# Sums and gated products of an attention stage move from VectorE to GpSimd, and a PSUM copy from ScalarE to VectorE

## The chip, the cores and the metric

The kernel runs on one core of a Trainium2 chip. The metric is the device time of one execution in microseconds. Names of engines: PE is TensorE, DVE is VectorE, ACT is ScalarE, POOL is GpSimd, SP is SyncE, which here only issues transfers.

## The reference

Two layers over 1024 tokens of 256 features (4 batches of 256). In each, with `xn = layernorm(x)`: `x = x + s * silu(f)`, where `s` is an attention of `xn` and `f` a mixture of experts of `xn`. What the diff touches is the end of layer zero:

- `f`: 16 experts, 4 of them for each token; a token's result is the weighted sum of its four experts' rows plus a bias term.
- `s`: causal softmax attention with 16 heads of 16 features, then a projection by `Wo`.
- `silu(f) = f * sigmoid(f)`, computed as `0.5 * f * (1 + tanh(f / 2))`.

Layer one then takes the layernorm of the new `x` (attention with a linear kernel, 32 experts). All arithmetic named here is in fp32.

## The kernel before

Layer zero's experts come first, its attention after them; layer one follows. Each engine has one instruction queue, written out in order, and queues meet only at semaphores.

**The expert rows come back during the attention.** The experts' weighted rows lie in DRAM, sorted by expert. In `gather_back` POOL issues 8 indirect transfers for each batch: two 128-token tiles, four rows each. Rows 0 and 2 of a token go to `fsum`, rows 1 and 3 to `fsum2`; most of them are added on landing, and `fsum2` holds the bias term beforehand. The second round on a tile waits until the first has landed (`s_four`). After the last batch POOL computes a power for the rows' scale (L621), three times, and then gathers for layer one.

**The attention is a schedule of steps.** `run_pairs` walks u over steps; a stage `(lag, every, work)` runs its item (u - lag) / every at step u, in the order of the list, and one with `ONCE` runs a single time, at step `lag`. An item of lag 0 is a pair of heads (32 pairs, 8 a batch). PE: `scores`, `turn_probs`, `turn_rows`, `project0`, `turn_back`, `attend`. DVE: `smallest` (the masked minimum of negated scores), `probs_turned` (copies of turned probabilities), `scale_rows`. ACT: `probs` (exponentials) and copies out of PSUM. Half a batch's attended rows are scaled, turned (`turn_rows`, PSUM bank 7), copied to `oTs` (`turned0`) and, at steps 13, 21, 29 and 37, projected into bank 7 (`project0`), which needs two such copies.

**The end of a batch before the change,** b = 0 to 3: DVE adds `fsum2` to `fsum` (`row_sums`, L1685, steps 12, 20, 28 and 33), ACT takes `tanh(f / 2)` (`gate_tanh`, L816, steps 13, 21, 29, 34), DVE forms `(1 + tanh) * f` (`gate0`, L1690), then `0.5 * that * projection` (`residual`, L1696, steps 13, 21, 29, 37), adds it to `x` (`add_residual`, L1702, two steps later) and takes row statistics (`row_stats`, L1707, four steps after `residual`). `turned0` stands on ACT (L812), at steps 8, 12, 16, ... 36. From the statistics come mean and scale of layer one's rows: `row_moments`, POOL's power, `rows_ahead` (L1722); for rows of batches 0 and 1 at steps 30 and 32, of batch 2 at 33 and 34, of batch 3 after the last step.

SP's transfers of layer one's expert weights wait for PE's progress in `attend` (`s_pv`); the shared expert's weights wait for `s_sum` too.

The waits on which the order around the change rests (`ge` waits only where the value is over zero):

```python
def project0(tt): ...  pe.wait_ge(s_oTr, b * 2 + 2)
def turn_back(m, j): ...  pe.wait_ge(s_oTr, m) ... pe.wait_ge(s_s, m // 2)
def gate_tanh(b, j): ac.wait_ge(s_sum, b + 1)
def row_stats(b, j): ve.wait_ge(s_x1, b + 1)
```

Of the kernel before, what the change touches and what calls it, by code (L numbers as in the profile page):

```python
# [22 lines left out]
BATCH, SEQ = 4, 256  # L23
# [51 lines left out]
def build_program(nc, x, consts, wqkv0, wo0, wr0, rb0, gub0, dnb0, gu0, dn0,  # L75
# [4 lines left out]
    with ctx:  # L80
# [3 lines left out]
        def sem(name):  # L84
            return ctx.enter_context(nc.semaphore(name))
# [46 lines left out]
        xr = sb("xr", [P, NTT, D])  # L132
# [186 lines left out]
        L = [Layer(0), Layer(1)]  # L319
# [5 lines left out]
            "wo_done", "s_read", "half_tanh", "gated"))  # L325
        s_four = [sem(f"four_rows_{j}") for j in range(4)]
        s_sum = sem("rows_summed")
        s_heads = [sem(f"heads_placed_{a}") for a in range(2)]
        s_x1 = sem("x1_ready")
        s_x1n = sem("x1_stats")  # L330
# [11 lines left out]
        def ge(eng, s, v):  # L342

            if v > 0:
                eng.wait_ge(s, v)
# [20 lines left out]
        def run_pairs(stages):  # L366

            run_steps(BATCH * HEADS // 2, BATCH * HEADS // 2, stages)
# [144 lines left out]
        def _(po):  # L513
# [70 lines left out]
            def gather_back(s):  # L584

                po.wait_ge(s.wexp_out, 2 + BATCH)
                for b in range(BATCH):
                    for r in range(2):
                        for half, rows in ((0, fsum), (1, fsum2)):
                            for i in (2 * b, 2 * b + 1):  # L590
                                k = 2 * r + half
                                ge(po, s_four[i % 2 * 2 + half], 32 * b + 16 * r)
                                po.indirect_dma_start(rows[:, i, :], None, ys_dram[s.n],  # L593
                                                      bass.IndirectOffsetOnAxis(ap=slotu[s.n][:, i * TOPK + k:i * TOPK + k + 1], axis=0),
                                                      compute_op=ALU.add if r or half else ALU.bypass).then_inc(s_four[i % 2 * 2 + half], 16)

            def tiles_stored(s):
                for j in range(4):
# [33 lines left out]
        def _(ac):  # L632
# [174 lines left out]
                    ac.wait_ge(s_oa, n // 2)  # L807
                ac.activation(otb[:, n % 2 * SEQ:(n % 2 + 1) * SEQ], ps[:, 6, n % 2 * SEQ:(n % 2 + 1) * SEQ], ACT.Copy).then_inc(s_otr, 1)

            def turned0(n, j):  # L810
                ac.wait_ge(s_oT, n + 1)
                ac.activation(oTs[:, n % 2, :], ps[:, 7, 0:SEQ], ACT.Copy).then_inc(s_oTr, 1)  # L812

            def gate_tanh(b, j):
                ac.wait_ge(s_sum, b + 1)
                ac.activation(ftanh, fsum[:, 2 * b:2 * b + 2, :], ACT.Tanh, scale=0.5).then_inc(s_fe, 1)  # L816

            def turned_rows(*tiles):
                return lambda n, j: [turned(L[1], i) for i in tiles]

            run_pairs([(13, 8, lambda b, j: gate_tanh(b, j) if b < BATCH - 1 else None), (1, 1, probs(1)), (2, 1, probs_turned_act),
                       (8, 4, turned0), (0, 1, probs(0)), (4, 2, attended),
                       (33, ONCE, turned_rows(0, 1)), (34, ONCE, turned_rows(2, 3)), (34, ONCE, lambda n, j: gate_tanh(BATCH - 1, j)),
                       (37, ONCE, turned_rows(4, 5))])

# [554 lines left out]
        def _(ve):  # L1380
# [62 lines left out]
            def choices(s, p):  # L1443
                picks(s, p)
                marks(s, p)
# [231 lines left out]
                ve.tensor_tensor(ost.rearrange("p t (h d) -> p t h d", d=DH), o[:, :, :, 0:DH],  # L1677
                                 rec[:, :, :].unsqueeze(3).broadcast_to([P, 2, HALF, DH]), ALU.mult).then_inc(s_on, 1)

            def row_sums(b, j):  # L1680

                for c in range(4):
                    ve.wait_ge(s_four[c], 32 * (b + 1))
                rows = slice(2 * b, 2 * b + 2)
                ve.tensor_tensor(fsum[:, rows, :], fsum[:, rows, :], fsum2[:, rows, :], ALU.add).then_inc(s_sum, 1)  # L1685

            def gate0(b, j):

                ve.wait_ge(s_fe, b + 1)
                ve.scalar_tensor_tensor(out=fsil, in0=ftanh, scalar=1.0, in1=fsum[:, 2 * b:2 * b + 2, :], op0=ALU.add, op1=ALU.mult).then_inc(s_sil, 1)  # L1690

            def residual(b, j):

                ve.wait_ge(s_sil, b + 1)
                ve.wait_ge(s_wo, b + 1)
                ve.scalar_tensor_tensor(out=fsil, in0=fsil, scalar=0.5, in1=ps[:, 7, :].rearrange("p (t n) -> p t n", t=2),  # L1696
                                        op0=ALU.mult, op1=ALU.mult).then_inc(s_s, 1)

            def add_residual(b, j):
                ve.wait_ge(s_s, b + 1)  # L1700
                rows = xr[:, bass.ds(b * 2, 2), :]
                ve.tensor_tensor(rows, rows, fsil, ALU.add).then_inc(s_x1, 1)  # L1702

            def row_stats(b, j):
                ve.wait_ge(s_x1, b + 1)
# [16 lines left out]
                    ve.tensor_scalar(xn[:, i, :], xr[:, i, :], mv[:, i, 0:1], rstd[:, i:i + 1], ALU.subtract, ALU.mult)\  # L1722
                      .then_inc(L[1].xn_ready, 1)

            def first(work):
                return lambda b, j: work(b, j) if b < BATCH - 1 else None

            run_pairs([(0, 1, smallest), (2, 1, probs_turned), (13, 8, first(gate0)), (17, 8, row_stats), (13, 8, residual), (15, 8, add_residual),
                       (7, 4, scale_rows), (12, 8, first(row_sums)),
                       (30, ONCE, lambda n, j: row_moments(0)), (32, ONCE, lambda n, j: rows_ahead(0)),  # L1730
                       (33, ONCE, lambda n, j: row_moments(1)), (33, ONCE, lambda n, j: row_sums(BATCH - 1, j)),
                       (34, ONCE, lambda n, j: rows_ahead(1)),
                       (36, ONCE, lambda n, j: choices(L[1], 0)), (36, ONCE, lambda n, j: gate0(BATCH - 1, j)),
                       (36, ONCE, lambda n, j: picks(L[1], 1))])
            row_moments(2)
            marks(L[1], 1)
            rows_ahead(2)
# [159 lines left out]
```

## Time and profile before

| | |
|---|---|
| time before, median of 3 runs | 470.47 us |
| lowest and highest of them | 466.91 and 470.95 us |
| the profiled execution | 464.28 us, its span 462.5 us |
| mean granted clock of TensorE | 0.981 |
| busy share of the span | PE 91%, DVE 72%, ACT 50%, POOL 50% |
| chain that ended last, by engine | PE 66%, DVE 14%, ACT 4%, POOL 2% |

Times in the trace are counted from the first instruction of the span. A chain of waits is followed back from the last instruction to what released each. Instructions of an engine overlap at their ends, so a row's duration is up to 0.1 us longer than the distance to the next start. Spans on POOL are rough. The attention of layer zero lies between about 180 and 265 us.

### The profile page before, as it was taken

How to read it: one execution, taken by the hardware profiler on the slowest of the kernel's cores; microseconds unless marked ns; L12 is line 12 of the kernel's file. 1: busy time of each engine (PE TensorE's matmuls, PEld its weight loads, DVE VectorE, ACT ScalarE, POOL GpSimd, SP SyncE). 2: the span in 40 equal slices, each digit the busy share in tenths (PEclk: the TensorE clock that was granted, in tenths of full speed). 3: DMA queues.
4: the chain of work that ended last, by engine and by line, in shares of the span. 5: the costliest groups of instructions: out<-in, count | busy, mean ns of one | idle time of the engine just before them, and what ended most of it. 6: DMA issues, size and time to landing. Idle time of an engine off the chain costs nothing.

```text
span 462.5 us, 10073 instructions
## 1 busy us (share of the span) xinstructions
PE 418.8 (91%) x3213; PEld 319.2 (69%) x3213; DVE 332.2 (72%) x1143; ACT 230.0 (50%) x572; POOL 231.1 (50%) x224
## 2 busy tenths in 40 slices
PE   8899999999999998888888899788897989937996
PEld 4747998899999997565666774465665654615685
DVE  5886799888766667788999987555656654413796
ACT  3373333444333437897999436244454457212831
POOL 2132788667543320878870101747777653773510
PEclk9999999999999999799999999999999999996999
DMA  8947998788899972497787740334444432331212
GB/s 245 412 147 243 337 285 266 233 276 277 293 298 307 314 253 70 108 235 149 156 203 222 274 119 11 92 110 142 140 149 142 143 103 86 102 102 52 69 45 69
DMA packets 42275, 84.18 MB, mean 182 GB/s; under 512 B 7136, under 2 KB 27104, under 8 KB 41584
## 3 DMA queue, kind: packets, MB, share of 16 engines
q1 hardware_dynamic: 30656, 60.99, 40.0%
q0 software_dynamic: 9936, 20.85, 18.1%
q10 hardware_dynamic: 1632, 1.71, 1.1%
q8 instruction: 27, 0.44, 0.4%
q14 instruction: 24, 0.20, 0.1%
HBM read 65.81 MB, written 15.60 MB: 176 GB/s over the span
## 4 chain that ended last, share of the span: by engine, by line
PE 66%; DVE 14%; another core or an unknown queue 6%; issue 5%; ACT 4%; DMA 3%; POOL 2%; ACTq 0%; DVEq 0%
PE ps L1126 15%; PE ps L1142 7%; PE ps L1077 5%; PE ps L1304 4%; PE ps L1227 4%; PE ps L1104 3%; PE ps L921 3%; PE ps L1315 3%; PE ps L1202 3%; PE ps L1245 2%; DMA til<-xn_rows,gidx 2%; PE ps L905 2%; PE ps L1063 2%; PE ps L1115 2%
## 5 line engine op out<-in xcount | busy, mean ns | idle before, releaser
L530 POOL DMA_INDIRECT til<-xn_rows,gidx x95 | 99.2, 1044 | 109.2 <-PE ps L1115 42.6
L1126 PEld LDWEIGHTS ps<-til,experts 128*128 128x128 f32 x752 | 90.4, 192 | 7.5 <-issue 3.1
L1126 PE MATMUL ps<-til,experts 128*128 128x128 f32 x752 | 92.2, 276 | 2.3 <-DVE til L1579 1.6
L739 ACT ACTIVATE til<-ps,wtile 128x256 f32<-128x256 f32 x95 | 42.2, 470 | 18.2 <-PE ps L1106 17.5
L706 ACT ACTIVATE til<-ps 128x256 f32<-128x256 f32 x47 | 18.0, 383 | 64.5 <-PE ps L1115 64.5
L792 ACT ACTIVATE til<-til,mxs 128x128 f32<-128x128 f32 (+1 forms) x128 | 48.9, 451 | 0.0
L1142 PE MATMUL ps<-experts,til 128*128 x188 | 48.4, 381 | 0.0
L1660 DVE CUSTOM_DVE_ANT_0 til<-ps,cst 128x128 f32<-128x128 f32 (+1 forms) x128 | 37.9, 353 | 5.3 <-PE ps L1202 2.8
L1077 PE MATMUL ps<-experts,til 128*64 x192 | 36.3, 332 | 1.1 <-issue 0.6
L1079 PE MATMUL ps<-xn,til 128*64 128x192 f32 x192 | 36.3, 332 | 0.0
L1142 PEld LDWEIGHTS ps<-experts,til 128*128 128x128 f32 x188 | 32.1, 190 | 2.8 <-issue 0.3
L1227 PE MATMUL ps<-cst,til 128*128 128x128 f32 x192 | 29.1, 290 | 5.2 <-DVE til L1669 4.0
L593 POOL DMA_INDIRECT rou<-sorted_rows,slotu x16 | 20.8, 1300 | 24.4 <-DMA sorted_rows<-til 19.4
L1576 DVE TENSOR_SCALAR til<-ps,bcol 128x128 f32<-128x128 f32 x47 | 16.4, 348 | 23.1 <-PE ps L1126 22.2
L1227 PEld LDWEIGHTS ps<-cst,til 128*128 128x128 f32 x192 | 21.6, 147 | 14.6 <-issue 8.6
L1594 DVE TENSOR_TENSOR til<-til,ps 128x192 f32<-128x192 f32 x24 | 8.5, 352 | 30.2 <-ACT til L725 24.3
L1077 PEld LDWEIGHTS ps<-experts,til 128*64 128x64 f32 x192 | 24.3, 136 | 8.4 <-issue 5.9
L1304 PE MATMUL ps<-att,experts 128*128 128x512 f32 x64 | 29.4, 608 | 0.0
L1104 PE MATMUL ps<-experts,til 96*64 x96 | 25.1, 383 | 4.5 <-issue 2.7
L1581 DVE SCALAR_TENSOR_TENSOR til<-til 128x256 f32<-128x256 f32 x47 | 27.9, 594 | 1.6
L718 ACT ACTIVATE til<-til 128x256 f32<-128x256 f32 x47 | 19.6, 418 | 18.8 <-DVE til L1577 16.6
L1587 DVE TENSOR_TENSOR til<-til 128x256 f32<-128x256 f32 x47 | 27.1, 576 | 2.6 <-DVE til L1581 0.5
(235 smaller groups left out, 936.5 us busy)
## 6 DMA issues: line engine op xcount, KB each, us to landing
experts<-in_gu SPq DMA_DIRECT2D x47, 512.0 KB
sorted_rows<-til SPq DMA_DIRECT2D x95, 128.0 KB
experts<-in_gu SPq DMA_DIRECT2D x8, 768.0 KB
experts<-in_dn SPq DMA_DIRECT2D x4, 1024.0 KB, 11.0
experts<-in_dn SPq DMA_DIRECT2D x8, 384.0 KB
til<-xn_rows,gidx POOLq DMA_INDIRECT x95
experts<-att SPq DMA_DIRECT2D x44, 32.0 KB
xr<-in_x SPq DMA_DIRECT2D x2, 512.0 KB, 4.3
```

Source lines behind the costliest of these rows:

```text
L530: po.indirect_dma_start(xg[:, t % 4, :], None, xn_dram[s.n], bass.IndirectOffsetOnAxis(ap=gidx[:, t:t + 1], axis=0))\
L739: ac.activation(ybuf[:, j, :], y, ACT.Copy, scale=wtile[:, t:t + 1])\
L792: ins = ac.activation(pr[h % len(pr)][:, cols], pr[h % len(pr)][:, cols], ACT.Exp, bias=mxs[:, h % len(pr), tt:tt + 1], scale=-1.0)
L1077: pe.matmul(ps[0:HALF_ROWS, 2 + p % 2, at], xgT1[:, p % 2, c, k, 0:HALF_ROWS], gu[:, bass.ds(e * (KD * w) + k * w, w)], start=(k == 0), st ...
L1079: mm = pe.matmul(ps[HALF_ROWS:P, 2 + p % 2, at], xgT1[:, p % 2, c, k, HALF_ROWS:P], gu_second[t % 4][:, k * w:(k + 1) * w], start=(k == 0) ...
L1104: pe.matmul(ps[0:HALF_ROWS, 6 + p % 2, at], hT1[:, p % 2, c, 0:HALF_ROWS], dn[0:F1, bass.ds(e * D, D)], start=True, stop=True)
L1126: mm = pe.matmul(ps[:, b0, m * P:(m + 1) * P], gw[:, j, k * w + m * P:k * w + (m + 1) * P], xgT[:, j % 2, k, :], start=(k == 0), stop=(k = ...
L1142: mm = pe.matmul(ps[:, 6 + j % 2, 0:D], hT[0:s.FP, j % 2, k, :], dn[0:s.FP, bass.ds(e * (s.KF * D) + k * D, D)], start=(k == 0), stop=(k = ...
L1227: mm = pe.transpose(ps[:, 4 + h % 2, n * P:(n + 1) * P], pr[h % len(pr)][:, n * P:(n + 1) * P], ident)
L1304: mm = pe.matmul(ps[:, n % 2 + 2 * w, :], wsgu_sb[:, k, w * SH + m * P:w * SH + (m + 1) * P], L[1].xnT[:, k, h * 512:(h + 1) * 512], start ...
L1581: ve.scalar_tensor_tensor(out=ubuf[:, j % 2, :], in0=ubuf[:, j % 2, :], scalar=1.0 - LIMIT, in1=gbuf[:, j % 2, :], op0=ALU.max, op1=ALU.mu ...
L1660: ve.tensor_tensor_reduce(out=pr[h % len(pr)][:, cols], in0=ps[:, h % 4, cols], in1=maskz[:, (1 - tt) * P:2 * P], scale=1.0, scalar=3.0e38 ...
```

## The change

POOL takes the sums of all four batches (`row_sums`), and for batches 0 to 2 the product with `f` and the addition to `x` (`add_gated`). In POOL's queue the sum of batch b - 1 stands behind the gathers of batch b, the pair of batch 0 behind the gathers of batch 2 and the sum of batch 1; the last two sums and two pairs stand behind all gathers. DVE's `gate0` and `add_residual` go; `residual` now forms `(1 + tanh) * projection`, and `last_gated` does batch 3's product and addition. The factor 0.5 moves into `turned0`, which goes from ACT to DVE, behind `row_stats` in the list. `gate_tanh` and `residual` wait for the buffers of the batch before. `row_stats` stands at steps 20, 28, 33 and 37. The semaphore names stay, with POOL counting `s_sum` and most of `s_x1`.

```diff
 # POOL, gather_back: behind the 8 gathers of batch b
+                    if b >= 1:
+                        row_sums(b - 1)
+                    if b == 2:
+                        add_gated(0)
+                row_sums(BATCH - 1)
+                for b in range(1, BATCH - 1):
+                    add_gated(b)
+            def row_sums(b):
+                for c in range(4):
+                    po.wait_ge(s_four[c], 32 * (b + 1))
+                rows = slice(2 * b, 2 * b + 2)
+                po.tensor_tensor(fsum[:, rows, :], fsum[:, rows, :], fsum2[:, rows, :], ALU.add).then_inc(s_sum, 1)
+            def add_gated(b):
+                rows = slice(2 * b, 2 * b + 2)
+                po.wait_ge(s_s, b + 1)
+                po.tensor_tensor(fsil, fsil, fsum[:, rows, :], ALU.mult).then_inc(s_prod, 1)
+                po.wait_ge(s_prod, b + 1)
+                po.tensor_tensor(xr[:, rows, :], xr[:, rows, :], fsil, ALU.add).then_inc(s_x1, 1)
 # ACT
-            def turned0(n, j):
-                ac.wait_ge(s_oT, n + 1)
-                ac.activation(oTs[:, n % 2, :], ps[:, 7, 0:SEQ], ACT.Copy).then_inc(s_oTr, 1)
             def gate_tanh(b, j):
                 ac.wait_ge(s_sum, b + 1)
+                ge(ac, s_s, b)
 ...
-                       (8, 4, turned0), (0, 1, probs(0)), (4, 2, attended),
+                       (0, 1, probs(0)), (4, 2, attended),
 # DVE: row_sums, gate0, add_residual removed
+            def turned0(n, j):
+                ve.wait_ge(s_oT, n + 1)
+                ve.tensor_scalar(oTs[:, n % 2, :], ps[:, 7, 0:SEQ], 0.5, None, ALU.mult).then_inc(s_oTr, 1)
+            def residual(b, j):
+                ve.wait_ge(s_fe, b + 1)
+                ve.wait_ge(s_wo, b + 1)
+                ge(ve, s_x1, b)
+                ve.scalar_tensor_tensor(out=fsil, in0=ftanh, scalar=1.0, in1=ps[:, 7, :].rearrange("p (t n) -> p t n", t=2),
+                                        op0=ALU.add, op1=ALU.mult).then_inc(s_s, 1)
+            def last_gated(n, j):
+                b = BATCH - 1
+                ve.wait_ge(s_s, b + 1)
+                ve.tensor_tensor(fsil, fsil, fsum[:, rows, :], ALU.mult).then_inc(s_sil, 1)
+                ve.wait_ge(s_sil, 1)
+                ve.tensor_tensor(xr[:, rows, :], xr[:, rows, :], fsil, ALU.add).then_inc(s_x1, 1)
 ...
-            run_pairs([(0, 1, smallest), (2, 1, probs_turned), (13, 8, first(gate0)), (17, 8, row_stats), (13, 8, residual), (15, 8, add_residual),
-                       (7, 4, scale_rows), (12, 8, first(row_sums)),
+            run_pairs([(0, 1, smallest), (2, 1, probs_turned), (20, 8, lambda b, j: row_stats(b, j) if b < 2 else None),
+                       (33, ONCE, lambda n, j: row_stats(2, j)), (13, 8, residual), (7, 4, scale_rows), (8, 4, turned0),
 ...
-                       (33, ONCE, lambda n, j: row_moments(1)), (33, ONCE, lambda n, j: row_sums(BATCH - 1, j)),
+                       (33, ONCE, lambda n, j: row_moments(1)),
 ...
-                       (36, ONCE, lambda n, j: choices(L[1], 0)), (36, ONCE, lambda n, j: gate0(BATCH - 1, j)),
-                       (36, ONCE, lambda n, j: picks(L[1], 1))])
+                       (36, ONCE, lambda n, j: choices(L[1], 0)), (36, ONCE, lambda n, j: picks(L[1], 1)),
+                       (37, ONCE, last_gated), (37, ONCE, lambda n, j: row_stats(BATCH - 1, j))])
```

## Rows read from the trace of the kernel before

**Rows 1.** Busy time by stretch, attention: length; busy PE, PEld, DVE, ACT, POOL; granted clock; DMA.
```profile
192.50:262.50 70.00, 62.26 (x719) 43.82 (x719) 63.22 (x294) 60.95 (x171) 42.37 (x31) 1.00 0.79 200
```

**Rows 2.** Waits of PE, 190 to 260 us: total, times, longest.
```profile
PE ps L1227 <- DVE til L1669: 3.0, 8, 0.8
```

**Rows 3.** Groups by line, 180 to 272 us: count | busy us, mean ns | idle before.
```profile
L1669 DVE COPY til<-ps 128x384 f32<-128x384 f32 x16 | 8.9, 554 | 1.0 <-PE ps L1227 0.9
L1707 DVE BATCH_NORM_STATS2 bnst<-xr 128x6 f32<-128x256 f32 x8 | 3.0, 414 | 0.0
L1685 DVE TENSOR_TENSOR rou<-rou,experts 128x512 f32<-128x512 f32 x4 | 2.7, 684 | 0.0
...
L812 ACT ACTIVATE rou<-ps 128x256 f32<-128x256 f32 x8 | 3.0, 379 | 1.8 <-PE ps L1264 1.8
```

**Rows 4.** Timeline of POOL, expert stage: start us, duration us, instruction [idle before].
```profile
57.39 1.28 POOL L557 TENSOR_TENSOR rou<-att,experts 128x512 f32<-128x512 f32 x1
58.74 1.35 POOL L559 TENSOR_TENSOR att<-att,experts 128x512 f32<-128x512 f32 x1
60.17 0.79 POOL L561 TENSOR_TENSOR att<-att,rou 128x256 f32<-128x256 f32 x1
```

**Rows 5.** Timeline of DVE, the same stretch.
```profile
57.08 1.88 DVE L1581 SCALAR_TENSOR_TENSOR til<-til 128x256 f32<-128x256 f32 x1
...
60.56 0.33 DVE L1577 TENSOR_SCALAR til<-ps,bcol 128x128 f32<-128x128 f32 x1
```

**Rows 6.** Timeline of POOL, attention: gathers of batches 0 to 3.
```profile
193.47 1.56 POOL L593 DMA_INDIRECT rou<-sorted_rows,slotu  x1 [0.30 <-issue]
...
200.81 0.97 POOL L593 DMA_INDIRECT rou<-sorted_rows,slotu  x1 [0.77 <-DMA rou<-sorted_rows,slotu]
...
211.35 1.79 POOL L593 DMA_INDIRECT experts<-sorted_rows,slotu  x1 [0.30 <-issue]
...
225.35 1.55 POOL L593 DMA_INDIRECT experts<-sorted_rows,slotu  x1 [0.30 <-issue]
...
239.66 1.54 POOL L593 DMA_INDIRECT experts<-sorted_rows,slotu  x1 [0.30 <-issue]
```

**Rows 7.** Timeline of ACT, attention: the first tanh.
```profile
209.72 0.64 ACT L816 ACTIVATE rou<-rou 128x512 f32<-128x512 f32 x1
```

**Rows 8.** The chain that ended last: start us, us, what; projections, then layer one's.
```profile
229.41 1.73 PE ps L1272 x8
...
247.48 1.73 PE ps L1272 x8
...
266.14 3.55 PE ps L905 x16
```

**Rows 9.** POOL's DMA queue, 245.0 to 246.2, then 246.2 to 248.0: packets, MB, share.
```profile
q0 software_dynamic: 90, 0.08, 41.7%
...
q0 software_dynamic: 1, 0.00, 0.1%
```

**Rows 10.** Timeline of DVE, attention: sum of batch 2, addition of batch 2, last rows.
```profile
246.40 0.68 DVE L1685 TENSOR_TENSOR rou<-rou,experts 128x512 f32<-128x512 f32 x1
...
253.79 0.68 DVE L1702 TENSOR_TENSOR xr<-xr,rou 128x512 f32<-128x512 f32 x1
...
268.27 0.74 DVE L1722 TENSOR_SCALAR xn<-xr,mv,rstd 128x256 f32<-128x256 f32 x2
```

**Rows 11.** Busy time by stretch, the attention's start; columns as in rows 1.
```profile
182.00:184.00 2.00, 0.58 (x13) 0.45 (x16) 1.44 (x10) 2.00 (x7) 0.00 (x0) 1.00 0.37 124
...
186.00:188.00 2.00, 1.68 (x10) 1.38 (x14) 1.79 (x10) 1.77 (x6) 1.39 (x3) 0.50 0.24 66
...
192.00:194.00 2.00, 2.00 (x30) 1.36 (x22) 0.78 (x3) 1.35 (x5) 1.70 (x2) 0.82 0.55 79
```

**Rows 12.** The chain that ended last: score matmuls at either clock.
```profile
187.84 1.59 PE ps L1202 x16
...
197.75 0.91 PE ps L1202 x16
```

More of the change, by code:

```diff
@@ L327, in build_program @@
         s_sum = sem("rows_summed")
+        s_prod = sem("gated_products")
         s_heads = [sem(f"heads_placed_{a}") for a in range(2)]
@@ L1678, in scale_rows @@
                                  rec[:, :, :].unsqueeze(3).broadcast_to([P, 2, HALF, DH]), ALU.mult).then_inc(s_on, 1)
-            def row_sums(b, j):
-                for c in range(4):
-                    ve.wait_ge(s_four[c], 32 * (b + 1))
-                rows = slice(2 * b, 2 * b + 2)
[L1685 to L1699, printed above, removed]
+            def turned0(n, j):
[9 more added lines that the diff above has]
+                b = BATCH - 1
+                rows = slice(2 * b, 2 * b + 2)
                 ve.wait_ge(s_s, b + 1)
-                rows = xr[:, bass.ds(b * 2, 2), :]
-                ve.tensor_tensor(rows, rows, fsil, ALU.add).then_inc(s_x1, 1)
+                ve.tensor_tensor(fsil, fsil, fsum[:, rows, :], ALU.mult).then_inc(s_sil, 1)
+                ve.wait_ge(s_sil, 1)
+                ve.tensor_tensor(xr[:, rows, :], xr[:, rows, :], fsil, ALU.add).then_inc(s_x1, 1)
             def row_stats(b, j):
@@ L1723, in rows_ahead @@
                       .then_inc(L[1].xn_ready, 1)
-            def first(work):
-                return lambda b, j: work(b, j) if b < BATCH - 1 else None
-            run_pairs([(0, 1, smallest), (2, 1, probs_turned), (13, 8, first(gate0)), (17, 8, row_stats), (13, 8, residual), (15, 8, add_residual),
-                       (7, 4, scale_rows), (12, 8, first(row_sums)),
+            run_pairs([(0, 1, smallest), (2, 1, probs_turned), (20, 8, lambda b, j: row_stats(b, j) if b < 2 else None),
+                       (33, ONCE, lambda n, j: row_stats(2, j)), (13, 8, residual), (7, 4, scale_rows), (8, 4, turned0),
                        (30, ONCE, lambda n, j: row_moments(0)), (32, ONCE, lambda n, j: rows_ahead(0)),
-                       (33, ONCE, lambda n, j: row_moments(1)), (33, ONCE, lambda n, j: row_sums(BATCH - 1, j)),
+                       (33, ONCE, lambda n, j: row_moments(1)),
                        (34, ONCE, lambda n, j: rows_ahead(1)),
-                       (36, ONCE, lambda n, j: choices(L[1], 0)), (36, ONCE, lambda n, j: gate0(BATCH - 1, j)),
-                       (36, ONCE, lambda n, j: picks(L[1], 1))])
+                       (36, ONCE, lambda n, j: choices(L[1], 0)), (36, ONCE, lambda n, j: picks(L[1], 1)),
+                       (37, ONCE, last_gated), (37, ONCE, lambda n, j: row_stats(BATCH - 1, j))])
             row_moments(2)
```

## The prediction

> **What bounds the kernel now.** The profiled execution took 464.28 us, of which the span is 462.5; the median of the three runs shown is 470.47. I work out a difference against the span and put it on the median, since both differ from run to run by more than the 1.8 us around the span.
>
> I read the busy times by stretch first, for the stage that the diff touches. From 192.5 to 262.5 us PE, DVE and ACT are each busy for 61 to 63 of 70 us, POOL for 42 [rows 1]. No engine has much to spare: work taken from DVE is worth only what PE waits for DVE, and any new wait in a queue shows. The largest such wait of PE in this stage is 3.0 us, for DVE's copies of the turned probabilities [rows 2]. So the gain on offer is small, and the question is when POOL delivers.
>
> **What moves, in prices.** DVE loses the four sums, the four `gate0` products and three of four additions: 128x512 pieces of about 0.68 us [rows 3], 11 x 0.68 = 7.5 us; of the fourth batch one product and the addition stay, as `last_gated`, so the net is 10 x 0.68 = 6.8 us. It gains eight PSUM copies of 128x256. No such copy on DVE is in the trace; the 128x384 one takes 0.55 (upper bound), 0.37 is two thirds of it (lower); I take 0.42, in all 3.4 us, 0.5 either way. ACT loses eight copies of 0.38 [rows 3], 3.0 us. `residual` keeps its form and price.
>
> POOL gains four sums, three products and three additions of 128x512 in fp32. The trace has such instructions on POOL in layer zero's expert stage: 1.28 and 1.35 us [rows 4]. I take 1.28 for a sum and 2.75 for a product and its dependent addition with the semaphore between them (1.35 + 1.35 + 0.05). The lower bound is DVE's 0.68, the upper 2.03 (1.35 plus one wait of 0.68 for DVE).
>
> Would DVE's remaining work be held up beside them? A DVE instruction with both inputs in SBUF, 128x256, took 1.88 us while POOL ran its two products, though one of 128x512 takes 0.68 [rows 3]; one with a PSUM operand took 0.33 beside POOL's next one [rows 4, 5]. What DVE keeps in this stage reads PSUM or one SBUF operand, so I cost this at nothing. The Trainium skill (SBUF — State Buffer, Who interferes with whom) says that a VectorE instruction with two SBUF inputs and a GpSimd instruction that reads SBUF exclude one another, and one with a single SBUF input does not contend. By that rule the term is the same zero; were it wrong for single inputs, ten POOL instructions could hold DVE some 13 us in all.
>
> **Who waits now.** POOL works in order, and between the new instructions stand the gathers, 8 a batch. Their issue runs without a pause through the stage.
>
> *First wait, ACT.* `row_sums(0)` stands behind batch one's gathers, the last of which ends at 211.35 + 1.79 = 213.1 [rows 6]; the sum is there at 214.4. ACT started this tanh at 209.72 [rows 7], so it would stand 4.8 us, with the exponentials of the next heads behind it, and DVE's `residual(0)` behind the tanh. PE has one head's exponentials in stock and loses about 3. But this is not what counts at the end.
>
> *Second wait, DVE.* Batch two's gathers, now from 214.7, end 1.2 later than before, at 225.35 + 1.55 + 1.2 = 228.1 [rows 6]. Then come sum (229.4), product and addition of batch zero: 232.2. DVE's `row_stats(0)` at step 20 waits for that addition, and behind it in DVE's queue stands `turned0(3)`, for which PE's output projection of batch one waits. With 0.74 for the two row statistics (two of 0.41, overlapped) [rows 3], 0.42 for the copy and 0.1 for semaphores the projection starts at 233.5, where it started at 229.41 [rows 8]: 4.1 late, which has swallowed the first wait.
>
> *Third wait, DVE, the one that counts.* Batch three's gathers start 5.3 later; the last issue ends at 239.66 + 1.54 + 5.3 = 246.5 [rows 6]. `row_sums(2)` is done at 247.8. `row_sums(3)` waits until those last gathers have landed. Before, their queue had 90 packets from 245.0 to 246.2 and a single one after that [rows 9], so they landed at 246.1, 4.9 after the last issue: weights that SP had just ordered were moving with them. Unhurried they may land within the 1.3 of `row_sums(2)` (lower bound); the upper bound is a gather of batch zero whose issue ended at 195.0 and for which POOL waited until 200.8, 5.8 [rows 6]. I take 4.4, since SP's order of weights comes late by 4.1 too, against 5.3 for the gathers: 250.9. Then sum (252.2), product and addition of batch one: 254.95. `row_stats(1)` at step 28 waits for it. DVE gets there at about 246.4 (there a sum started before [rows 10]) + 4.1 = 250.5, stands 4.5 us, and holds `turned0(5)` and with it PE's projection of batch two. This starts at 254.95 + 0.74 + 0.42 + 0.1 = 256.2 instead of 247.48 [rows 8]: **8.7 late.** With the early landing it is 5.6, with the late one 10.1.
>
> *After that.* POOL's last pair, batch two, runs from about 258.7 to 261.4 and the power on POOL that the rows' scale needs ends before 263; DVE reaches `rows_ahead(0)` at about 264. The addition at 253.79, which the chain of waits passes through, is gone (0.60 to the next start), and a copy of 0.35 has come before the same rows: -0.25 [rows 10]. At the end `choices(0)` waits for the last copy (PE's turn and 0.4), and one product more stands between `residual(3)` and the row statistics: the last rows are ready about 1.1 later. They were ready at 268.27 + 0.74 = 269.0, while PE was busy with projections until 266.14 + 3.55 = 269.7 [rows 8, 10]: 0.7 is covered, 0.4 counts. If that cover went, it would be 1.1. From there on everything hangs on this path.
>
> Sum: 8.7 - 0.25 + 0.4 = **+8.9 us**: 473.2 on the profiled execution, 479.4 on the median (1.9%). Its own range is 476 to 481.5 (+5.6 to +10.7).
>
> **Rivals.**
>
> *The clock falls in the third wait* (chance 0.22). PE would stand for 4 to 5 us before the late projection. Once before it was busy for only 0.58 of 2 us, and then had the lower level, 1.2 GHz (0.50 of the granted clock), from 186 until 192.7 [rows 11]. Sixteen score matmuls took 1.59 there and 0.91 later [rows 12]; 6.7 us of such work loses 6.7 x (1 - 0.91 / 1.59) = 2.9, some of it beside DVE. I put 2.4 on it: 481.8. Against it: the first two waits are shorter, and their loss is swallowed by the third. The Trainium skill (TensorE: Matmul & The Clock Gate, What's actually happening) holds that the lower level is the array's state when idle and that activity lifts it; the trace agrees in that stretch, and by that rule alone the fall would be certain.
>
> *POOL's sums cost its queue nothing* (0.12). Spans on POOL are rough; if the sums run while the gathers' descriptors still drain, the last gather ends at 241.2 and lands at 246.1 as before. Then sum, product and addition give 250.1, and the projection starts at 251.4: +3.9 + 0.15 = 474.5. Against it: in the expert stage gathers and products stand one behind the other.
>
> *The other side: not slower* (0.07). One mechanism: POOL has batch one's addition out before DVE reaches step 28, at 246.4. Then DVE's and ACT's relief is what is left, and half of the 3.0 us that PE waits for DVE's copies [rows 2] comes back: -1.5, 469.0. That decides only if the whole POOL chain comes 8.5 us earlier than worked out, for instance if the gathers issue faster than their rows show, and land at once.
>
> *The sums are held up* (0.07). Each of the seven POOL instructions on the chain (the sum of batch two lies beside the landing) takes the upper 2.03: 7 x 0.68 = +4.8 more, 484.
>
> **How the numbers follow.** The forecast has 0.52. Its range and those of the clock, of the free sums and the held ones reach from 474 to 484; with the runs' own spread (466.91 to 470.95) I give 472 to 485, which leaves out the not-slower case and the extremes. A measurement of this kernel can tell about 1%, 4.7 us. Slower by more than that are the forecast, the clock and the held sums, 0.81; the free sums and most of the not-slower case lie within, with noise 0.16; 0.03 is left for faster.
>
> **What would show it.** In the trace of the changed kernel: ACT idle before the first tanh until POOL's first sum at about 214.4; DVE idle ahead of its row statistics twice, released by POOL's additions at about 232 and 255; PE's three projections after batch zero starting 4 and then 9 late; POOL idle between its third and fourth sum, released by the gathers' landing; the granted clock at 256 to 263. POOL sums well away from 1.28, or row statistics that never wait for POOL, would prove me wrong; a landing well before 250 would show only in the size.

## The result: 1.4% slower, and the profile after

| | before | after |
|---|---|---|
| median, 10 runs each, same chip | 468.28 us | 474.88 us |
| lowest and highest | 465.58 and 470.95 us | 472.25 and 479.68 us |
| the profiled execution | 464.28 us, span 462.5 | 475.32 us, span 473.5 |
| mean granted clock there | 0.981 | 0.970 |

The ratio is 1.0138 [1.0099, 1.0178], in square brackets the 95% interval; ratios leave out slow runs, more than 1.5% above the fastest of their kernel, such as the 479.68 here. That is 6.5 us on the 470.47 of the forecast, with 4.7 to 8.4 as its interval. The forecast said 479.4, which is +8.9. The time lies inside the forecast's range and the sign is right, but the size is 2.4 us too large, outside that interval.

The two profiled executions differ by 11 us, more than the timed runs do. The profile of before lies below the lowest of its timed runs and the one of after in the middle of its own, so places are read from the profiles below and sizes from the timed runs. After's stage also begins 1.9 us later, at 187.25 where it began at 185.34 (the first of POOL's gathers). That is no work of the change, which comes into the queues only behind it (experiment 8, with the same order of work up to there, has 184.65), so times of the stage are counted from there.

**The three waits.** The page of after, the chain that ended last (shares of the span by engine). POOL has 10% of it where it had 2%, DMA 7%, PE 52% where it had 66%:

```profile
PE 52%; DVE 14%; POOL 10%; issue 7%; DMA 7%; another core or an unknown queue 5%; ACT 3%; SPq 1%; POOLq 0%; ACTq 0%; DVEq 0%
```

Timeline of POOL in after: start us, duration us, instruction, idle time before it and what ended it. In order: the stage's first gather; the last gather of batch one, the sum of batch zero behind it and the next gather; the sum of batch one with batch zero's product and addition; the last gather of all with the sum of batch two; the sum of batch three with batch one's product and addition.

```profile
187.25 0.94 POOL L594 DMA_INDIRECT rou<-sorted_rows,slotu  x1 [19.18 <-DMA sorted_rows<-til]
...
212.98 1.55 POOL L594 DMA_INDIRECT experts<-sorted_rows,slotu  x1 [0.30 <-issue]
213.96 1.86 POOL L610 TENSOR_TENSOR rou<-rou,experts 128x512 f32<-128x512 f32 x1
215.98 1.01 POOL L594 DMA_INDIRECT rou<-sorted_rows,slotu  x1 [0.16 <-issue]
...
228.83 1.85 POOL L610 TENSOR_TENSOR rou<-rou,experts 128x512 f32<-128x512 f32 x1
230.07 1.85 POOL L616 TENSOR_TENSOR rou<-rou 128x512 f32<-128x512 f32 x1
232.00 1.28 POOL L618 TENSOR_TENSOR xr<-xr,rou 128x512 f32<-128x512 f32 x1
...
245.31 1.55 POOL L594 DMA_INDIRECT experts<-sorted_rows,slotu  x1 [0.30 <-issue]
246.29 1.86 POOL L610 TENSOR_TENSOR rou<-rou,experts 128x512 f32<-128x512 f32 x1
252.03 1.26 POOL L610 TENSOR_TENSOR rou<-rou,experts 128x512 f32<-128x512 f32 x1 [3.88 <-DMA experts<-sorted_rows,slotu]
253.25 1.26 POOL L616 TENSOR_TENSOR rou<-rou 128x512 f32<-128x512 f32 x1
254.59 1.26 POOL L618 TENSOR_TENSOR xr<-xr,rou 128x512 f32<-128x512 f32 x1
```

A row of 1.86 overlaps the end of the row ahead of it (213.96 is before 212.98 + 1.55); counted from there it is 1.29, and rows that stand alone are 1.26 to 1.28. So a sum costs POOL what rows 4 said, and the next gather starts only behind it (215.98): the rival in which the sums cost POOL's queue nothing is out. Between the sums of batches two and three POOL stands 3.9 us for the landing of the last gathers.

Timeline of ACT, then of DVE, in after: ACT's first tanh behind POOL's sum, then DVE's row statistics of batches zero and one, and the copy behind the second of them.

```profile
215.85 0.63 ACT L836 ACTIVATE rou<-rou 128x512 f32<-128x512 f32 x1 [3.05 <-POOL rou L610]
```

```profile
233.32 0.75 DVE L1724 BATCH_NORM_STATS2 bnst<-xr 128x6 f32<-128x256 f32 x2 [1.18 <-POOL xr L618]
...
255.88 0.75 DVE L1724 BATCH_NORM_STATS2 bnst<-xr 128x6 f32<-128x256 f32 x2 [4.80 <-POOL xr L618]
256.55 0.41 DVE L1702 TENSOR_SCALAR rou<-ps 128x256 f32<-128x256 f32 x1
```

In this execution these are the three waits of the forecast, where it put them and with the releasers that it named: 3.05, 1.18 and 4.80 us. The last is the longest, and the copy that PE's projection needs starts right behind it.

Timeline of PE in after: the four output projections. The third waited 4.93 us for the copy.

```profile
212.51 1.89 PE L1292 MATMUL ps<-wo,rou 128*128 128x256 f32 x8
...
234.45 1.99 PE L1292 MATMUL ps<-wo,rou 128*128 128x256 f32 x8 [1.31 <-DVE rou L1702]
...
257.01 3.78 PE L1292 MATMUL ps<-wo,rou 128*128 128x256 f32 x8 [4.93 <-DVE rou L1702]
...
273.79 1.97 PE L1292 MATMUL ps<-wo,rou 128*128 128x256 f32 x8
```

From the stage's first gather they start after 25.3, 47.2, 69.8 and 86.5 us, where before had 24.4, 43.9, 62.0 and 77.1 [rows 8 has the second and third of these in the chain's own times]. So the second is 3.3 late and the third 7.8; the fourth is 9.5 late, after a third that took 3.78 instead of 1.89. Busy time by stretch in after (columns as in rows 1) shows why the third took long:

```profile
252.00:254.00 2.00, 0.08 (x1) 0.00 (x0) 0.00 (x0) 1.27 (x4) 1.97 (x2) 1.00 0.80 221
254.00:256.00 2.00, 0.00 (x0) 0.00 (x0) 0.12 (x1) 0.00 (x0) 1.77 (x2) 0.58 0.41 172
256.00:258.00 2.00, 0.99 (x2) 0.84 (x3) 2.00 (x12) 0.46 (x2) 0.00 (x0) 0.50 0.00 0
...
260.00:262.00 2.00, 2.00 (x20) 1.02 (x20) 0.82 (x2) 0.00 (x0) 0.34 (x1) 0.71 0.00 0
```

PE stands from 252 to 257, the granted clock falls to 0.50, the 1.2 GHz level, and comes back at about 261. The rival of the clock came true in this execution, on top of the third wait.

### The profile page after: what moved, and what is told of

It is laid out like the page before. It is cut to its first block, busy times and chain, and to the rows that moved or that the text cites. A ratio compares the mean times of both kernels' runs of the same rounds, so it can differ in the third digit from the quotient of the medians.

```text
span 473.5 us, 10077 instructions
## 1 busy us (share of the span) xinstructions
PE 422.2 (89%) x3213; PEld 321.3 (68%) x3213; DVE 328.7 (69%) x1141; ACT 227.8 (48%) x564; POOL 239.8 (51%) x234
## 4 chain that ended last, share of the span: by engine, by line
PE 52%; DVE 14%; POOL 10%; issue 7%; DMA 7%; another core or an unknown queue 5%; ACT 3%; SPq 1%; POOLq 0%; ACTq 0%; DVEq 0%
PE ps L1146 14%; PE ps L1162 6%; PE ps L1097 6%; POOL experts L594 4%; PE ps L1324 4%; PE ps L1124 4%; POOL rou L594 3%; PE ps L941 3%; PE ps L1335 3%; PE ps L1083 2%; DMA experts<-in_gu 2%; PE ps L1135 2%; DMA til<-xn_rows,gidx 1%; DMA rou<-sorted_rows,slotu 1%
## 5 line engine op out<-in xcount | busy, mean ns | idle before, releaser
L531 POOL DMA_INDIRECT til<-xn_rows,gidx x95 | 96.9, 1020 | 112.5 <-PE ps L1135 44.4
L1247 PE MATMUL ps<-cst,til 128*128 128x128 f32 x192 | 30.9, 299 | 5.0 <-DVE til L1689 2.1
```

What stands on the lines that cost most here:

```text
L531: po.indirect_dma_start(xg[:, t % 4, :], None, xn_dram[s.n], bass.IndirectOffsetOnAxis(ap=gidx[:, t:t + 1], axis=0))\
L1247: mm = pe.transpose(ps[:, 4 + h % 2, n * P:(n + 1) * P], pr[h % len(pr)][:, n * P:(n + 1) * P], ident)
```

## The experiments

**Theories.** The first is the forecast's: POOL delivers late because its sums stand behind gathers, and the waits cost the time. Its rivals: POOL's work holds DVE up at SBUF; the copy, moved to DVE, is the cost; the fall of the clock is the larger part.

**1. The same work, earlier in POOL's queue.** The kernel after, with sum and pair put between the first and the second round of gathers, where the rows are there already, and the last sum put behind the first power.

```diff
-                    if b >= 1:
-                        row_sums(b - 1)
-                    if b == 2:
-                        add_gated(0)
-                row_sums(BATCH - 1)
-                for b in range(1, BATCH - 1):
-                    add_gated(b)
+                        if r == 0 and b >= 1:
+                            row_sums(b - 1)
+                        if r == 0 and b >= 2:
+                            add_gated(b - 2)
+                add_gated(2)
 ...
             for n, (t0, t1) in enumerate(EARLY_ROWS):
+                if n == 1:
+                    row_sums(BATCH - 1)
```

> The changed kernel with the same instructions on the same engines, but POOL's in another order: each sum stands after the first four gathers of the next batch, the pairs of batches 0 and 1 after the first four gathers of batches 2 and 3, the pair of batch 2 behind the last gather, and the last sum behind the first power. Order theory (the time went into waits for POOL's place in its queue): ACT waits under 0.5 us for the first tanh, DVE under 0.5 us for row statistics, the projection of batch two starts where it did before the change (within 1 us), time 465 to 469. Port theory (POOL and DVE hold each other up on SBUF): the waits go but the time stays at 472 to 476, and DVE's or POOL's instructions show longer durations than 0.42 and 1.3. Copy theory (the copy on DVE ahead of the projection is the loss): 472 or more, since the copy is still on DVE.

Measured: 468.39, before beside it 468.68; ratio 0.9961 [0.9930, 0.9993]. Groups by line of this kernel, 180 to 285 us (count | busy us, mean ns | idle before):

```profile
L608 POOL TENSOR_TENSOR rou<-rou,experts 128x512 f32<-128x512 f32 x4 | 6.8, 1711 | 0.0
...
L1702 DVE TENSOR_SCALAR rou<-ps 128x256 f32<-128x256 f32 x8 | 3.3, 417 | 0.8 <-PE ps L1284 0.8
L1724 DVE BATCH_NORM_STATS2 bnst<-xr 128x6 f32<-128x256 f32 x8 | 3.0, 416 | 0.0
...
L836 ACT ACTIVATE rou<-rou 128x512 f32<-128x512 f32 x4 | 2.5, 626 | 0.0
```

Row statistics and tanh wait for nothing, POOL's and DVE's prices are those of after, and the loss is gone. That rules out the port and the copy as its cause, both of which are in this kernel in full, and shows that it was POOL's order. The expected place of the third projection was missed, though: it starts 66.9 us behind the first gather and not 62.0, behind a stop at 219 and a stretch at the lower clock that are told of below.

**2. The same with the copy back on ACT,** `turned0` there with `scale=0.5` at its old place in ACT's list.

```diff
+            def turned0(n, j):
+                ac.wait_ge(s_oT, n + 1)
+                ac.activation(oTs[:, n % 2, :], ps[:, 7, 0:SEQ], ACT.Copy, scale=0.5).then_inc(s_oTr, 1)
 ...
```

> The reordered kernel with the copy of the turned rows back on ACT (scaled by 0.5 there). Order theory: within 1 us of the reordered kernel with the copy on DVE, either side; ACT gets 3.0 us more to do and DVE 3.3 less. Copy theory: 2 us or more faster than the reordered kernel, 466 to 468.

Measured: 467.2, ratio 0.9990 [0.9950, 1.0029]. The intervals of 1 and 2 overlap: where the copy stands can't be told from nothing.

**3. The copy alone,** in the kernel before: `turned0` on DVE, its factor 0.5 taken from `residual`.

```diff
+            def turned0(n, j):
+                ve.wait_ge(s_oT, n + 1)
+                ve.tensor_scalar(oTs[:, n % 2, :], ps[:, 7, 0:SEQ], 0.5, None, ALU.mult).then_inc(s_oTr, 1)
 ...
```

> The kernel before with one part of the change alone: the copy of the turned rows on DVE instead of ACT, with the factor 0.5. Sums, products and additions stay on DVE. Order theory: 467 to 470, since the copy is 0.42 us on DVE against 0.38 on ACT and DVE is as full as ACT: at most 8 x 0.42 = 3.4 us more on DVE, of which under half shows. Copy theory: 472 or more.

Measured: 470.46, ratio 1.0033 [0.9999, 1.0066]; at most 3.1 us, and not shown to be anything.

**4. The sums alone,** in the kernel before: the four sums on POOL, placed as in 1; products and additions stay on DVE.

```diff
+                        if r == 0 and b >= 1:
+                            row_sums(b - 1)
 ...
```

> The kernel before with one part of the change alone, placed early: POOL takes the four sums, each after the first four gathers of the next batch, the last one behind the first power; products, additions and the copy stay where they were. Order theory: no wait for POOL, DVE has 4 x 0.68 = 2.7 us less to do, 467 to 469: same or up to 1.5 us faster than before. Port theory: 470 or more.

Measured: 466.64, ratio 0.9978 [0.9935, 1.0021]. Four POOL instructions placed early cost nothing that can be measured.

**5. Only the first wait removed.** The kernel after with the sums of batches zero to two early; the pairs and the last sum stay behind.

```diff
-                    if b >= 1:
-                        row_sums(b - 1)
+                        if r == 0 and b >= 1:
+                            row_sums(b - 1)
```

> The changed kernel, with only the sums of batches 0 to 2 earlier in POOL's queue, each after the first four gathers of the next batch. The first wait goes (ACT idle under 0.5 us before the first tanh); POOL's other work and with it the third wait stay where they were. Swallowing theory (the third wait alone sets the end): the projection of batch two starts as late as before this edit, counted from the first gather of the stage (69.5 to 72.5 us behind it), 473.5 to 476. Rival (the first wait and the clock after it count by themselves): 470 to 472.5.

Measured: 476.71, ratio 1.0171 [1.0084, 1.0258]; nothing was won. Its waits, 190 to 285 us (total, times, longest):

```profile
DVE bnst L1724 <- POOL xr L618: 9.6, 2, 5.1
...
POOL rou L610 <- DMA experts<-sorted_rows,slotu: 6.0, 1, 6.0
```

ACT no longer waits for POOL, and DVE stands 9.6 us at the row statistics where after had 6.0: the time saved ahead of the second and third wait is stood out in them. The third projection starts 72.5 us behind the first gather, at the edge of what was expected and no earlier than in after. In this execution the third wait swallows what is saved ahead of it, as the forecast had it.

**6. Only the third wait removed.** The kernel after with batch one's pair ahead of the last sum, so that it doesn't wait for the last landing.

```diff
+                add_gated(1)
                 row_sums(BATCH - 1)
-                for b in range(1, BATCH - 1):
-                    add_gated(b)
+                add_gated(2)
```

> The changed kernel, with only the product and addition of batch one ahead of the last sum, so that they don't wait for batch three's gathers to land. The first and second wait stay; the third falls from 4.8 us to under 1. Swallowing theory: the time falls to what the second wait leaves, +4 against before, 471 to 473. Rival (the first wait and the clock after it count by themselves, so the third adds little): under 1 us less than the changed kernel, 474 to 475.

Measured: 471.53, before beside it 470.39, ratio 1.0044 [0.9991, 1.0096]. By these times, without a profile, the third wait is worth 0.9%, 4.4 us, against 1.0138; what is left above experiment 1, 1.0044 against 0.9961, is 3.9 us for the other two. Each of the two is uncertain by some 3 us, as the intervals stand, and experiment 7, which takes the third wait away too, finds 0.6 us.

**7. The landing earlier.** The kernel after; SP's weights of step 11 in `attend` ordered at step 13 instead, clear of the last gathers.

```diff
-(9, (2,), (6,)), (11, (3,), (7,)), (13, (4,), ())):
+(9, (2,), (6,)), (13, (3, 4), (7,))):
```

> The changed kernel, with one pair of SP's transfers of layer one's weights (1.1 MB, ordered while batch three's gathers are under way) put off until the next point at which SP orders weights. Landing theory (the gathers of batch three land late because these weights move with them): POOL's wait between its third and fourth sum falls from 3.9 us to under 1.5, the third wait of DVE from 4.8 to under 2.5, the projection of batch two comes 2 us or more earlier, 471.5 to 473.5. If the landing is the gathers' own time: POOL's wait stays at 3 to 4.5 and the time at 474 to 477. Nothing is lost later in either case, since these weights are needed at about 290.

Measured: 472.19, ratio 1.0126 [1.0075, 1.0177]. Timeline of POOL here:

```profile
244.26 1.55 POOL L594 DMA_INDIRECT experts<-sorted_rows,slotu  x1 [0.30 <-issue]
245.25 1.87 POOL L610 TENSOR_TENSOR rou<-rou,experts 128x512 f32<-128x512 f32 x1
248.19 1.27 POOL L610 TENSOR_TENSOR rou<-rou,experts 128x512 f32<-128x512 f32 x1 [1.07 <-DMA experts<-sorted_rows,slotu]
```

POOL waits 1.1 us for the landing instead of 3.9, and DVE no longer waits at the third place. In after, SP ordered those weights just ahead of the last gather's issue (245.31); timeline of SP:

```profile
243.17 0.35 SPq L483 DMA_DIRECT2D experts<-in_gu  x1
243.57 0.44 SPq L487 DMA_DIRECT2D experts<-in_dn  x1
```

The landing goes with this order in the other profiles as well. Where SP began to order the weights ahead of the end of the last gather's issue, the landing came 4.7 to 6.8 us behind that end (after and experiments 5, 8 and 11); where it began 0.6 us behind that end, 2.4 and 2.6 us (10 and 9). The gathers, then, land late when weights move with them. But the projection of batch two, expected 2 us or more earlier, starts 69.2 us behind the first gather, where after has 69.8, and the time can't be told from after's. The delay is there already at the second projection, 50.9 instead of after's 47.2: the first wait (2.2 us of ACT) comes ahead of it, then a stop that is told of below and a stretch at 1.2 GHz from about 222 to 228.

**8. Work for PE in the third wait.** The kernel after with 40 matmuls on a constant, of which nothing is used, ahead of the third projection.

```diff
+                        if b == 2:
+                            pe.wait_ge(s_otr, 13)
+                            for _ in range(40):
+                                pe.matmul(ps[:, 6, SEQ:2 * SEQ], ones_bf[:, :], ones_bf[:, :].unsqueeze(1).broadcast_to([P, 2, P]), start=True, stop=True)
```

> The changed kernel, with PE kept at work in the third wait: 40 bf16 matmuls of 256 columns on constants (about 0.11 us each, 4.3 in all) into a half bank that the next attended heads overwrite, ahead of the projection of batch two; nothing uses their result. The third wait of DVE stays at about 5 us. Clock theory: the granted clock stays at 1.0 from 250 to 265, the projection of batch two takes under 2 us instead of 3.6 to 3.8, and the time falls by 1.5 to 2.5 against the changed kernel: 472.5 to 474.5. If the clock costs nothing, since DVE is what is behind: 474.5 to 477 as without it.

Measured: 473.73, ratio 1.0136 [1.0038, 1.0233]. The wait that was to be filled had shrunk in this execution: DVE stood 1.37 us at the third place, not 5, and its copy was done at 255.33. PE was in the 40 matmuls from 253.70 until the projection at 258.07, so these held it up by 2.7 us themselves.

**9. The same in the first wait too,** with 25 more such matmuls ahead of head 25's `turn_probs`, their results also unused.

```diff
+                    if h == 25:
+                        pe.wait_ge(s_otr, 5)
+                        for _ in range(25):
+                            pe.matmul(ps[:, 6, SEQ:2 * SEQ], ones_bf[:, :], ones_bf[:, :].unsqueeze(1).broadcast_to([P, 2, P]), start=True, stop=True)
```

> The changed kernel, with PE kept at work in the first and in the third wait: 25 bf16 matmuls of 256 columns between the two turns at which PE waited for the first tanh to be over, and 40 ahead of the projection of batch two; nothing uses their result. The waits stay. Clock theory: the granted clock stays at 1.0 from 205 to 270, mean clock at the level of the kernel before or above (0.97 to 0.98), 471 to 473. If the clock spells cost nothing beyond the waits: 474 to 476.

Measured: 473.89, ratio 1.0158 [1.0075, 1.0240]; the expected gain was missed. Timelines of DVE and PE in this kernel, the third place:

```profile
253.53 0.74 DVE L1732 BATCH_NORM_STATS2 bnst<-xr 128x6 f32<-128x256 f32 x2
254.19 0.41 DVE L1710 TENSOR_SCALAR rou<-ps 128x256 f32<-128x256 f32 x1
...
254.44 4.53 PE L1297 MATMUL ps<-ones_bf 128*128 128x256 bf16 x40
...
258.81 1.89 PE L1300 MATMUL ps<-wo,rou 128*128 128x256 f32 x8
```

Here the third wait is not there at all: POOL waited only 1.27 us for the landing, DVE's row statistics wait for nothing and the copy is done at 254.60. The 40 matmuls alone make the projection 4.2 us late. Busy time by stretch (columns as in rows 1):

```profile
218.00:220.00 2.00, 0.18 (x2) 0.00 (x0) 0.10 (x2) 0.21 (x1) 1.70 (x2) 0.98 0.45 62
220.00:222.00 2.00, 1.48 (x12) 1.16 (x16) 0.85 (x3) 1.92 (x6) 1.69 (x2) 0.50 0.52 68
...
256.00:258.00 2.00, 2.00 (x21) 1.79 (x19) 0.17 (x1) 1.18 (x4) 0.00 (x0) 1.00 0.64 260
258.00:260.00 2.00, 2.00 (x15) 1.79 (x14) 0.00 (x0) 0.00 (x0) 0.00 (x0) 1.00 0.00 0
```

With PE at work the clock holds at 1.00 ahead of the third projection, which takes 1.89 us in 8 and 9, and it holds in 7 and 10, where no wait comes ahead of it. It falls to 0.50 behind the longer stands of PE for such a copy (4.93 us in after, 4.70 and 5.23 in 5, 3.61 in 11), and not behind the one of 1.31 in after. The Trainium skill (TensorE: Matmul & The Clock Gate, What's actually happening) has the lower level as the array's state when idle; these rows agree. What the fall costs, though, 8 and 9 don't measure, as they set a hold-up of their own in place of it. A stretch at the lower clock lay at 216 to 227 in 8 and at 220 to 227 in 9 besides; in 9 it came although the 25 matmuls filled PE's first wait (212.76 to 215.65).

**10. The copy ahead of the row statistics** in DVE's list (kernel after), so that the waiting row statistics don't hold it.

```diff
-            run_pairs([(0, 1, smallest), (2, 1, probs_turned), (20, 8, lambda b, j: row_stats(b, j) if b < 2 else None),
-                       (33, ONCE, lambda n, j: row_stats(2, j)), (13, 8, residual), (7, 4, scale_rows), (8, 4, turned0),
+            run_pairs([(0, 1, smallest), (2, 1, probs_turned), (8, 4, turned0), (20, 8, lambda b, j: row_stats(b, j) if b < 2 else None),
+                       (33, ONCE, lambda n, j: row_stats(2, j)), (13, 8, residual), (7, 4, scale_rows),
```

> The changed kernel, with the copy of the turned rows ahead of the row statistics in DVE's list, so that PE's projection is not held behind DVE's second and third wait. Order theory: PE projects during the wait and DVE is late with the next minima instead; at most 1.5 us better than the changed kernel, 473 to 475. If the held copy were the whole of the loss: 469 to 471.

Measured: 471.64, ratio 1.0121 [1.0018, 1.0224], of three runs; this can be told neither from after nor from half its loss. In the profile the edit had nothing to act on, as the row statistics wait for nothing. Timelines of ACT, PE and DVE:

```profile
215.46 0.63 ACT L836 ACTIVATE rou<-rou 128x512 f32<-128x512 f32 x1 [4.32 <-POOL rou L610]
...
236.87 1.89 PE L1292 MATMUL ps<-wo,rou 128*128 128x256 f32 x8
...
255.23 0.74 DVE L1724 BATCH_NORM_STATS2 bnst<-xr 128x6 f32<-128x256 f32 x2
...
255.81 1.89 PE L1292 MATMUL ps<-wo,rou 128*128 128x256 f32 x8
```

The gathers landed 2.4 us behind their last issue here, and still the third projection is at 69.1 us, with the second at 50.2: behind a first wait of 4.32 us, the clock is at 0.50 from 218 to 228.

**11. After again.**

> The changed kernel unaltered, a second profile on the chip of the others. All theories: 473 to 477. Order theory: the same three waits (about 3 us of ACT before the first tanh, 1 us and 5 us of DVE before row statistics). Clock theory (a good part of the loss is TensorE at 1.2 GHz after the third wait): the granted clock falls to 0.5 within 3 us of the late projection of batch two again, and that projection takes over 3 us instead of 1.73.

Measured: 476.18, ratio 1.0126 [1.0075, 1.0178]. The second profile has two of the three waits (ACT 1.25 us; DVE 3.47 at the third place, with POOL standing 5.5 for the landing); at the second place DVE doesn't wait for POOL. The second projection is 51.0 and the third 72.7 us behind the first gather, the third takes 3.56 us, and behind the first gathers there are three stretches at the lower clock (about 205 to 208, 222 to 229 and 259 to 263) where the first profile had one.

**12. Before again.**

> The kernel before unaltered, a second profile. If the first profile, 464.3 us, is a quick execution of the same chain, this one takes 466 to 470 and loses the rest in the attention of layer zero and ahead of it, not after; the projections of batches one and two then start 1 to 4 us later than 229.3 and 247.3. If it is at 464 to 465 again, the distance between the profiles of before and after, 11 us, is no more than a bias of the profile.

Measured: 468.06, ratio 1.0004. Timelines of POOL and PE in this profile: the first gather, the second and the third projection.

```profile
185.35 0.94 POOL L593 DMA_INDIRECT rou<-sorted_rows,slotu  x1 [18.73 <-DMA sorted_rows<-til]
```

```profile
229.75 1.89 PE L1272 MATMUL ps<-wo,rou 128*128 128x256 f32 x8
...
247.67 1.89 PE L1272 MATMUL ps<-wo,rou 128*128 128x256 f32 x8
```

The places are those of the first profile within 0.5 us, and the execution took 465.81: both profiles of before are quicker than the median of its timed runs. The late projections that were expected of this run, to explain that, aren't there. Its runs go by their mean granted clock, roughly: 464.83 and 465.31 at 0.981, 465.81 to 469.88 at 0.970 to 0.974, 471.44 at 0.963.

**The places side by side.** Waits in us: ACT for POOL's sum at the first tanh, DVE for POOL's addition at the row statistics of batches zero and one. Projections in us behind the stage's first gather.

| profile | first wait | second | third | 2nd projection | 3rd projection |
|---|---|---|---|---|---|
| before | 0 | 0 | 0 | 43.9 | 62.0 |
| 1, reordered | 0 | 0 | 0 | 47.4 | 66.9 |
| after | 3.05 | 1.18 | 4.80 | 47.2 | 69.8 |
| 11, after again | 1.25 | 0 | 3.47 | 51.0 | 72.7 |
| 5, no first wait | 0 | 4.56 | 5.09 | 48.0 | 72.5 |
| 7, weights later | 2.17 | 0 | 0 | 50.9 | 69.2 |
| 10, copy first | 4.32 | 0 | 0 | 50.2 | 69.1 |

So about the same delay at the third projection comes about in two ways: by the third wait, or by the first wait with a stretch at the lower clock behind it and no later wait at all. Each row is one execution, though, and experiment 1 shows that a late place need not be a longer time: its third projection is 4.9 us later than in before.

## Why the forecast was right in sign and too large

- **Prices: right.** A sum 1.26 to 1.30 us (1.28 said); product to end of addition 2.60 (2.75 said); the copy 0.415 (0.42 said).
- **No hold-up at SBUF: right.** `residual`, with one SBUF input, takes 688 ns as before. Of the masked minima in after, the 16 beside POOL's new instructions take 285 and 419 ns (two shapes), and the 104 others the same; experiment 1 bounds whatever is left of it. The Trainium skill's rule (SBUF — State Buffer, Who interferes with whom) gave the same zero, and these rows agree.
- **First wait: right in place; its size varies, and "not what counts at the end" held only in part.** In after's first profile it is 3.05 us of ACT, not 4.8: the sum came 0.5 earlier than said, counted from the stage's start, and ACT reached its tanh 1.2 later than in rows 7. In other profiles with the same order it is 1.25 to 4.85. In experiment 5 taking it away gained nothing, but in 7 and 10 there is no later wait to swallow it, and the third projection is 2.2 to 2.3 us later than in experiment 1, which has the lower clock at that place but no wait.
- **Second wait: oversized by 0.8, and not always there.** In after's first profile the second projection is 3.3 late, not 4.1. In 7, 10 and 11 DVE does not wait there at all, and the second projection is later still.
- **Third wait: oversized by 0.9 in place.** Third projection 7.8 late, not 8.7, in after's first profile. Two errors of its terms partly cancel. The last issue ended 3.8 later than before, not 5.3: the groups by line have the 32 gathers at 45.1 us of POOL where they took 45.9, and their second rounds at 0.5 us of waiting for landings instead of 1.1. The landing came 5.0 behind the last issue's end (246.86 to 251.87 in the chain), not 4.4.
- **The clock: given 0.22 as a rival, it fell in both profiles of after.** In the first profile the fourth projection is 1.7 us later against before than the third, less than the 2.4 that were put on it; what the fall costs in the timed runs is not measured. The forecast had the clock fall in the third wait alone. In 7 to 11 it also lies low from between 216 and 222 until 227 to 229, ahead of the second projection, for which the forecast had no term.
- **The rest of the work: the term that was mis-sized.** The sum had -0.25 for what DVE and ACT are spared, and +0.4 at the end. Without waits the moved work wins a little: 0.9961 is -1.8 us (-0.3 to -3.3). That it is the relief of DVE and ACT is my reading; experiments 2 to 4, which take it apart, can't be told from nothing. After against experiment 1, POOL's late place in all costs 1.0138 / 0.9961, 1.8% or 8.3 us, close to the 8.7 that the forecast put on its waits. 8.3 less 1.8 is the 6.5 measured; that is the same measurement divided in two, and no check of it. The "not slower" rival had this relief at -1.5, half of PE's waits [rows 2]; it ought to have stood in the forecast's own sum. The price of 8.3 contains the clock, which the runs don't separate.
- **"The third wait is the one that counts" is not shown.** Taken away alone it gives 4.4 us in experiment 6, near the forecast's 8.7 less the 4.1 of the second wait that lies beneath it, but nothing that can be measured in experiment 7. Its price by itself stays open between the two.
- **The base** was mis-set too: 470.47, the median of three runs, stood 2.2 above that of the ten.

What is shown is that the loss comes from POOL's order, since the same work in another order loses nothing. What stays open: how the 8.3 us divide among the waits and the clock, and why the timed runs of before are 2 to 4 us slower than its two profiles.

**Faster than both.** Experiment 1 beats after by 1.8% and before by 0.4% [0.1, 0.7]. That second gain is small, one of many ratios taken here, and its interval ends just under 1, so it is a hint. What is firm is that the move costs nothing if the sums and pairs stand where POOL's rows have already landed.

## What to carry to other kernels

Work moved to an idle engine is priced less by its duration than by its place in that engine's queue: ask what stands ahead of it there, and put it at the first point where its inputs are present. When a queue waits for several late results in a row, the waits overlap: time saved ahead of a late one is stood out in it (experiment 5), so take all of them away and don't add them up. Before reading an experiment that fills or removes a wait, look whether the wait was there in its profile. Add what the relieved engines give back as a term of its own, by the same bounds as the losses.

## What the runs showed that was not expected

**A joint stop of ACT, DVE and PE,** with a fall of the clock behind it. Timelines of ACT, DVE and PE in experiment 9:

```profile
220.08 0.38 ACT L831 ACTIVATE til<-ps 128x256 f32<-128x256 f32 x1 [1.87 <-remote]
220.13 0.56 DVE L1697 COPY til<-ps 128x384 f32<-128x384 f32 x1 [2.03 <-remote]
...
220.52 1.11 PE L1282 MATMUL ps<-cst,til 128*128 128x128 f32 x4 [2.33 <-ACT til L831]
```

ACT and DVE stand some 2 us and are released within 0.05 us of one another by what the views call remote. The trace's semaphore times tell more. What they wait for is counted up by PE alone: by `attend` at 220.06 and by `turn_probs` at 220.11, while PE's rows of these matmuls end at 217.21 and 217.69 (the ends of matmuls are modelled). So PE's results came 2.4 to 2.9 us later than its rows show, and ACT and DVE were waiting for PE. What held PE up isn't known. Its clock lies at 0.50 from about 220 to 227. The same pair stands in the profiles of experiments 1 (218.9), 7 (220.7) and 11 (221.0), each with the lower clock behind it, and such a pair with no fall of the clock in before again (217.4). In before PE's results are 1.3 to 1.7 us late at this place. As such a stop differs between executions of one kernel, a place read from one profile can be off by several us: in experiment 1 the third projection is 4.9 us later than in before, and the timed runs show nothing of it.

**Gathers beside a weight load land late:** 5.0 us behind the end of the last issue in after, 2.4 when the weights came later (experiment 7: 245.81 to the sum's start at 248.19).
